# The down product of a quantised layer: one fp32 product per chunk in place of three split ones

**Profile.** How to read it: one execution, slowest core, us unless ns; L and a number is a source line. 1 busy time by engine, 2 the same in 40 slices (tenths; PEclk the granted TensorE clock), 3 DMA queues, 4 the chain that set the end, 5 groups by cost and what they waited for, 6 DMA issues and landing times.

```text
span 818.9 us, 12915 instructions
## 1 busy us (share of the span) xinstructions
PE 582.1 (71%) x3591; PEld 501.1 (61%) x3591; DVE 575.5 (70%) x1374; ACT 469.3 (57%) x1060; POOL 267.0 (33%) x269
## 2 busy tenths in 40 slices
PE   6559999999999977769400026656755879999860
PEld 6458998999899966648300014534534668777650
DVE  6789776767676655649888876787743766677762
ACT  4645665666565624549795947766432456665540
POOL 0777763001720037000000001140577720076274
PEclk9999999999999998969755558999755879999995
DMA  9939542113411022000000022000012312345342
GB/s 338 357 105 319 169 113 59 48 30 80 102 52 44 20 59 52 10 0 1 0 0 0 0 79 75 2 1 0 33 52 90 103 56 83 87 124 145 97 138 62
DMA packets 67248, 65.25 MB, mean 80 GB/s; under 512 B 8304, under 2 KB 56944, under 8 KB 67184
## 3 DMA queue, kind: packets, MB, share of 16 engines
q1 hardware_dynamic: 58992, 47.52, 18.7%
q0 software_dynamic: 8192, 16.92, 7.3%
HBM read 31.34 MB, written 33.07 MB: 79 GB/s over the span
## 4 chain that ended last, share of the span: by engine, by line
PE 44%; DVE 21%; ACT 15%; issue 7%; POOL 7%; DMA 5%; SPq 0%; POOLq 0%; DVEq 0%; ACTq 0%
PE bank L568 4%; POOL xrows L1972 4%; PE bank L556 3%; ACT gate_s L1080 3%; DMA xg<-xrows 3%; ACT gate_s L1092 3%; PE bank L547 3%; PE bank L549 3%; PE bank L548 3%; PE bank L865 3%; PE bank L591 2%; POOL xrows L1937 2%; PE bank L504 2%; PE bank L845 1%; PE bank L843 1%
## 5 line engine op out<-in xcount | busy, mean ns | idle before, releaser
L1951 POOL DMA_INDIRECT hrow<-yrows,idx x64 | 62.9, 982 | 159.6 <-DMA yrows<-ysb 141.0
L1985 POOL DMA_INDIRECT hsrow<-yrows,idx x64 | 60.7, 948 | 89.3 <-DMA yrows<-ysb 70.4
L1937 POOL DMA_INDIRECT xrows<-hrow,idx x64 | 66.3, 1036 | 40.6 <-DVE idx L1330 21.4
L568 PE MATMUL bank<-wall,hT_hi 128*128 (+1 forms) x255 | 78.4, 342 | 0.6 <-DVE wall L1295 0.6
L1972 POOL DMA_INDIRECT xrows<-hsrow,idx x64 | 62.0, 968 | 47.5 <-DVE idx L1330 28.4
L1991 POOL TENSOR_TENSOR wall<-wall_raw,wall 128x512 fp32r<-128x512 f32 x8 | 10.0, 1275 | 206.4 <-ACT wall L1165 206.4
L865 PE MATMUL bank<-wall,hT_hi 128*128 x170 | 62.0, 365 | 12.6 <-DVE hT_lo L1858 8.4
L1446 DVE SCALAR_TENSOR_TENSOR h<-bank,xg,silu 128x352 f32<-128x352 f32 x85 | 49.4, 582 | 21.8 <-ACT silu L980 18.1
L680 PE MATMUL bank<-con,tiny 128*1 128x128 f32 x5 | 1.9, 373 | 85.4 <-DVE tiny L1592 85.4
L1853 DVE TENSOR_TENSOR h<-bank,gelu 128x256 f32<-128x256 f32 x85 | 36.0, 423 | 33.6 <-ACT gelu L1233 29.5
L980 ACT ACTIVATE silu<-bank,xg 128x352 f32<-128x352 f32 x85 | 48.2, 567 | 15.8 <-PE bank L549 15.7
(11 more groups left out here) (318 smaller groups left out, 2033.7 us busy)
## 6 DMA issues: line engine op xcount, KB each, us to landing
yrows<-ysb SPq DMA_DIRECT2D x170, 64.0 KB
xrows<-zeros SPq DMA_DIRECT2D x11, 792.0 KB, 9.0
xg<-xrows SPq DMA_DIRECT2D x19, 264.0 KB, 3.0
xg<-xrows SPq DMA_DIRECT2D x19, 256.0 KB, 3.2
wall_raw<-in_w_up SPq DMA_DIRECT2D x8, 352.0 KB, 10.7
tok<-in_x SPq DMA_DIRECT2D x4, 512.0 KB, 8.7
wall_raw<-in_w SPq DMA_DIRECT2D x2, 1024.0 KB, 6.7
out<-orow SPq DMA_DIRECT2D x8, 256.0 KB, 2.2
```

What stands on the lines that cost most here:

```text
L568: last = pe.matmul(y, hT_hi[0:rows, n % 2, at], weights(n, rows, DOWN0 + 2 * P * c, 2 * P), start=(c == 0), stop=(c == 2))
L1937: nc.gpsimd.indirect_dma_start(out=xrows[c], out_offset=bass.IndirectOffsetOnAxis(ap=idx[:, k, s:s + 1], axis=0), in_=hrow[:, s, :], in_of ...
L1951: nc.gpsimd.indirect_dma_start(out=yg[:, k, s - STEP0[c], :], out_offset=None, in_=yrows[c], in_offset=bass.IndirectOffsetOnAxis(ap=idx[:, ...
L1985: nc.gpsimd.indirect_dma_start(out=yg3[q % 4][:, k, j, :], out_offset=None, in_=yrows3[c], in_offset=bass.IndirectOffsetOnAxis(ap=idx[:, k ...
```

**Starting point.**

- median of 3 runs: 817.52 us
- the profiled execution, by the clock of the device: 820.68 us
- its span in the trace: 818.9 us
- mean granted PE clock: 0.867 of full
- busy in the span: PE: 582.1 us (71%)
- DVE: 575.5 us (70%)
- ACT: 469.3 us (57%)
- POOL: 267.0 us (33%)
- the chain that ended last: PE, DVE, ACT, POOL: 44%, 21%, 15%, 7%

**Task.**

```python
def _L1_ffn_ref(x, w_gate, w_up, w_down):
    x = act_qdq(x)                                # whole numbers of 16 bits times a scale
    up = act_qdq(x @ lpbq_dequant(w_up).T)
    gate = act_qdq(x @ lpbq_dequant(w_gate).T)
    sig = fixed_qdq_u16(jax.nn.sigmoid(gate))
    gate = act_qdq(gate * sig)
    o = act_qdq(gate * up)
    return o @ lpbq_dequant(w_down).T             # the product that is changed; o has 384 columns
...
x = x + _L1_ffn_ref(_L1_cond_ref(x, ...), w_gate, w_up, w_down)
x = x + _L2_ffn_ref(_L2_cond_ref(x, cond_1024, w), rhs)
x = x + _L3_ffn_ref(_L3_cond_ref(cond_1024, x, W, b, alpha), Wg, W1, W2)
```

**Modification.** The down weights are kept unsplit in fp32 (`l1_down`), as are the rounded activations (`oq`), and one fp32 product per chunk replaces three. ACT takes the offset off chunk 0 (`first_o`); DVE takes it off chunks 1 and 2, straight from the rounded values (`rest_o`). The nine weight blocks are turned in groups of 4, 2 and 3 instead of 4, 4 and 1, and the last group has no low half.

```diff
+L1_TURNS = [range(0, 4), range(4, 6), range(6, 9)]
...
-            ("oq_hi", [P, 3, N], F32R), ("oq_lo", [P, 3, N], F32R), ("lstm_rest", [P, 640], F32)]]
+        oq, _ = [keep(n, s, d) for n, s, d in [("oq", [P, 3, N], F32), ("lstm_rest", [P, 2176], F32)]]
...
-                ("gate_s", [P, NB * 3 * N], F32), ("l1_hi", [P, 9, P], F32R), ("l1_lo", [P, 9, P], F32R),
+                ("gate_s", [P, NB * 3 * N], F32), ("l1_hi", [P, 6, P], F32R), ("l1_lo", [P, 6, P], F32R),
+                ("l1_down", [P, 3, P], F32), ("sig_s", [P, 2, 3 * N], F32)]]
...  PE, layer2
-                        pe.wait_ge(oq_lo_done, 3 * i + c + 1)
-                        product(GV[0][:, :], l1_hi[:, 6 + c, :], l1_lo[:, 6 + c, :], oq_hi[:, c, :],
-                                oq_lo[:, c, :], start=(c == 0), stop=(c == 2)).then_inc(o_mm, 1)
+                        if c == 0:
+                            pe.wait_ge(o_first_done, i + 1)
+                        else:
+                            pe.wait_ge(o_rest_done, 2 * i + c)
+                        pe.matmul(GV[0][:, :], l1_down[:, c, :], oq[:, c, :], start=(c == 0), stop=(c == 2)).then_inc(o_mm, 1)
...  ACT
-            def high_o(i, c):
-                act.wait_ge(ot_done, 3 * i + c + 1)
-                need(act, o_mm, 3 * i + c - 2)
-                nc.scalar.activation(oq_hi[:, c, :], o_int[:, c * N:(c + 1) * N], ACT.Identity,
-                                     bias=col(NMAG)).then_inc(oq_hi_done, 1)
+            def first_o(i):
+                act.wait_ge(ot_done, 3 * i + 1)
+                need(act, o_mm, 3 * i - 2)
+                nc.scalar.activation(oq[:, 0, :], o_int[:, 0:N], ACT.Identity, bias=col(NMAG)).then_inc(o_first_done, 1)
...  ACT, layer2
-                    high_o(i + 1, 0)
+                    first_o(i + 1)
...
-                if ahead:
-                    high_o(i + 1, 1)
                 if tail:
                     recur_state(i - 2, 3)
-                if ahead:
-                    high_o(i + 1, 2)
                 high_weights3(i - 1)
...  DVE
-            def low_o(i, c):
-                dve.wait_ge(oq_hi_done, 3 * i + c + 1)
-                dve.scalar_tensor_tensor(out=oq_lo[:, c, :], in0=o_int[:, c * N:(c + 1) * N], scalar=MAGIC,
-                                         in1=oq_hi[:, c, :].bitcast(F32), op0=ALU.subtract,
-                                         op1=ALU.subtract).then_inc(oq_lo_done, 1)
+            def rest_o(i, c):
+                dve.wait_ge(ot_done, 3 * i + c + 1)
+                need(dve, o_mm, 3 * i + c - 2)
+                dve.tensor_scalar(oq[:, c, :], o_int[:, c * N:(c + 1) * N], MAGIC, None, ALU.subtract).then_inc(o_rest_done, 1)
...  DVE, layer2
-                if ahead:
-                    low_o(i + 1, 0)
                 if tail:
                     recur(i - 2, 3)
...
                 if ahead:
-                    low_o(i + 1, 1)
-                    low_o(i + 1, 2)
+                    rest_o(i + 1, 1)
+                    rest_o(i + 1, 2)
```

More of the change, by code:

```diff
@@ L168, in mixer_kernel @@
             ("wx_lo", [P, N], F32R)])
-        oq_hi, oq_lo, _ = [keep(n, s, d) for n, s, d in [
-            ("oq_hi", [P, 3, N], F32R), ("oq_lo", [P, 3, N], F32R), ("lstm_rest", [P, 640], F32)]]
+        oq, _ = [keep(n, s, d) for n, s, d in [("oq", [P, 3, N], F32), ("lstm_rest", [P, 2176], F32)]]
         cell = keep("cell", [P, P])
@@ L228, in mixer_kernel @@
         layer1 = ExitStack()
-        (gate_s, l1_hi, l1_lo, sig_s) = [
+        (gate_s, l1_hi, l1_lo, l1_down, sig_s) = [
             layer1.enter_context(nc.sbuf_tensor(n, s, d)) for n, s, d in [
-                ("gate_s", [P, NB * 3 * N], F32), ("l1_hi", [P, 9, P], F32R), ("l1_lo", [P, 9, P], F32R),
-                ("sig_s", [P, 2, 3 * N], F32)]]
+                ("gate_s", [P, NB * 3 * N], F32), ("l1_hi", [P, 6, P], F32R), ("l1_lo", [P, 6, P], F32R),
+                ("l1_down", [P, 3, P], F32), ("sig_s", [P, 2, 3 * N], F32)]]
         dmod, ysT, rhs_q, lsc = [
@@ L300, in mixer_kernel @@
             sem, ["z_mm", "zt_mm", "gates_done", "gate_done", "uv_done", "cell_done", "tcell_done", "part_max"])
-        l1q_done, l1T_mm, l1_hi_done, l1_lo_done = map(sem, ["l1q_done", "l1T_mm", "l1_hi_done", "l1_lo_done"])
+        l1q_done, l1T_mm, l1_kept, l1_lo_done = map(sem, ["l1q_done", "l1T_mm", "l1_kept", "l1_lo_done"])
         prep_in, prep_mm, prep_act, wh_halved = map(
@@ L310, in mixer_kernel @@
         g2_done, o_done = map(sem, ["g2_done", "o_done"])
-        (ot_done, oq_hi_done, oq_lo_done, o_mm, x2T_done, modx_done, l2_mm, norm_done, linv_done, q2_done, q2T_mm, qT_done, acc_mm, f1_done,
+        (ot_done, o_first_done, o_rest_done, o_mm, x2T_done, modx_done, l2_mm, norm_done, linv_done, q2_done, q2T_mm, qT_done, acc_mm, f1_done,
          fT_mm, x3T_done) = map(sem, [
-             "ot_done", "oq_hi_done", "oq_lo_done", "o_mm", "x2T_done", "modx_done", "l2_mm",
+             "ot_done", "o_first_done", "o_rest_done", "o_mm", "x2T_done", "modx_done", "l2_mm",
              "norm_done", "linv_done", "q2_done", "q2T_mm",
@@ L436, in load_rows3 @@
                              xrows3[c][first * P:(first + n) * P, :].rearrange("(j p) d -> p j d", p=P)).then_inc(xg_in[r], 16)
-            sp.wait_ge(oq_lo_done, 3 * NB)
+            sp.wait_ge(o_rest_done, 2 * NB)
             load_rows3(0)
@@ L651, in turn_l1 @@
                 need(pe, l1_lo_done, b)
-                for n in range(4 * b, min(4 * b + 4, 9)):
-                    last = pe.transpose(GV[3][:, n % 4 * P:(n % 4 + 1) * P], l1_q[:, n * P:(n + 1) * P], ident)
+                for k, n in enumerate(L1_TURNS[b]):
+                    last = pe.transpose(GV[3][:, k * P:(k + 1) * P], l1_q[:, n * P:(n + 1) * P], ident)
                 last.then_inc(l1T_mm, 1)
@@ L669, in _ @@
                     if s > TURN_L1[-1]:
-                        pe.wait_ge(l1_lo_done, 3)
+                        pe.wait_ge(l1_kept, 3)
                     keep_awake(2)
@@ L693, in up_gate @@
                             xq_hi[:, b, :], xq_lo[:, b, :]).then_inc(ug_mm, 1)
-            pe.wait_ge(l1_lo_done, 3)
+            pe.wait_ge(l1_lo_done, 2)
             up_gate(0, 0)
@@ L1036, in high_l1 @@
                 act.wait_ge(l1T_mm, b + 1)
-                nc.scalar.copy(l1_hi[:, 4 * b:min(4 * b + 4, 9), :].rearrange("p n d -> p (n d)"),
-                               GV[3][:, 0:min(4, 9 - 4 * b) * P]).then_inc(l1_hi_done, 1)
+                some = L1_TURNS[b]
+                to = l1_hi[:, some.start:some.stop, :] if b < 2 else l1_down[:]
+                nc.scalar.copy(to.rearrange("p n d -> p (n d)"), GV[3][:, 0:len(some) * P]).then_inc(l1_kept, 1)
             high_x1(TAIL_PARTS[TAIL[0]])
@@ L1129, in round_o @@
             def round_o(i, c):
-                need(act, oq_lo_done, 3 * i + c - 2)
+                need(act, o_rest_done if c else o_first_done, 2 * i + c - 2 if c else i)
                 act.nop()
@@ L1212, in _ @@
                 round_o(0, c)
-                high_o(0, c)
+                if c == 1:
+                    first_o(0)
             layer2(0, middle=False, tail=False)
@@ L1557, in step_t @@
                     low_x1(TAIL_PARTS[s + 2])
-                if s - 1 in TURN_L1:
+                if s - 1 in TURN_L1[:2]:
                     low_l1(TURN_L1.index(s - 1))
             def low_l1(b):
-                dve.wait_ge(l1_hi_done, b + 1)
-                at = slice(4 * b, min(4 * b + 4, 9))
-                dve.tensor_tensor(l1_lo[:, at, :].rearrange("p n d -> p (n d)"), GV[3][:, 0:min(4, 9 - 4 * b) * P],
+                dve.wait_ge(l1_kept, b + 1)
+                at = slice(L1_TURNS[b].start, L1_TURNS[b].stop)
+                dve.tensor_tensor(l1_lo[:, at, :].rearrange("p n d -> p (n d)"), GV[3][:, 0:len(L1_TURNS[b]) * P],
                                   l1_hi[:, at, :].rearrange("p n d -> p (n d)").bitcast(F32),
@@ L1830, in layer2 @@
                 if ahead:
-                    low_o(i + 1, 1)
-                    low_o(i + 1, 2)
-            for c in range(3):
-                low_o(0, c)
+                    rest_o(i + 1, 1)
+                    rest_o(i + 1, 2)
+            for c in range(1, 3):
+                rest_o(0, c)
             layer2(0, middle=False, tail=False)
```

**After the run.** Run time went down by 0.58%.

The changed kernel takes 813.58 us (median of 17 runs, 811.67 to 816.94), the kernel before 819.49 us beside it (17 runs, 816.51 to 821.44). The medians are 5.9 us apart. The ratio of the runs is 0.9942, with a 95% interval of 0.9929 to 0.9954: 0.58% faster, about 4.7 us.

A forecast was written before the change was run, and what follows sets the result against it. The second half was taken as bound by a closed chain through ACT, DVE and PE, later blocks hidden behind POOL; four blocks at 0.9 us less 0.5 at the start gave about 3 us, 0.4%: 814.5 us, range 811.3 to 818.3.

The forecast's parts named there:

- four blocks at 0.9 us: Blocks where POOL's subtraction contends with DVE: each wins towards 0.9 us; four, less 0.5 us at the start, give about 3 us.
- DVE's last steps: Two low halves at a block's end, 2.15 us on the chain: as single-source passes they save 0.5 us beside the POOL wait.
- ACT's passes: ACT loses two 0.7 us passes a block, casts weights earlier, POOL starts about 0.7 us earlier: win rises from 0.5 towards 0.9.
- PE's price: Down product: an fp32 chunk costs 0.15 to 0.35 us more, twice that at half clock; first block loses about 0.5 us.
- the hiding: In later blocks the first two fp32 chunks fit on PE before the state returns; no size given.
- The rest stays: Beyond the summed blocks and the seventh block, the kernel keeps its time: no change.
- bound by ACT's rounding: The seventh block is limited by ACT's rounding of rows; no gain was counted for it.

**Why the prediction was right in its side and range, and where its steps missed.**

The forecast was 814.5 us, 0.4% faster, from a gain of four blocks at 0.9 us less 0.5 us for PE. Measured were 813.58 us and 0.58%. The side and the range held; the gain was under-sized, by about 1.7 us of 4.7. That the whole came so near is in part luck: inside the stage that the sum was made for, the traces gain only 1.9 us of their 7.1 (93.73 us for 95.60), and the rest arises outside it. The stage is taken here from the last spread maximum, a PE product ahead of the first changed block, to the first scatter index that DVE writes for POOL.

**The main cause.** The gain comes from the lighter passes of ACT and DVE, not from replacing three PE products with one. With these passes and the three products kept, the kernel took 0.42% less than before (ratio 0.9958, 0.9939 to 0.9977); with the fp32 product alone 0.23% more (1.0023, 1.0006 to 1.0039). In the first of these the down product's weights and low halves are not the reference's, in the second the low halves are left out of the sum. Taking either part of the passes away took the gain of the whole away. ACT's two dropped passes let it cast the expert weights 0.6 us earlier against DVE, and so POOL starts and ends its subtraction earlier, on which DVE's last steps before the recurrence wait. With those passes put back the gain was gone (1.0004); with them put back behind the casts 0.41% was there again (0.9959). DVE's form is the other part: with a two-source pass of 0.68 us in place of 0.42 the gain was gone too in the median (0.9990, 0.9964 to 1.0017), though four of its twelve times, 812.8 to 813.8 us, were those of the change. Neither showed it alone: the short pass in the old kernel gave 0.9999 (0.9982 to 1.0016), the casts moved ahead in the old kernel 0.9989 (0.9966 to 1.0012), which leaves room for a third of a per cent. DVE's third pass of each block, dropped too, was not tested by itself; in the trace before, DVE still waited 0.28 us for ACT behind it in the fifth block, so it hid there.

**DVE's last steps: right in kind.** Said was that the two passes beside POOL fall by 0.5 us, and by 0.9 with POOL earlier. The pair fell from 2.23 to 1.69 us in the timelines, and the small step on 128x4 elements ahead of it from 0.82 to 0.21 us: about 1.1 us a block together. But at the fifth block the kernel was only 2.2 us ahead: DVE's reduction of the rows started 58.27 us after the last spread maximum, against 60.51. The Trainium skill, "VectorE: DVE Perf Modes", section "Mode 2×_2P — use both read ports for one tensor", says that an fp32 subtraction of one SBUF tensor can use both read ports and run at double rate, one with two tensors not; the trace agrees, 0.42 against 0.68 us. The Trainium skill, "SBUF — State Buffer", section "Who interferes with whom", says that DVE and GpSimd block each other for a whole instruction where DVE uses that mode, and that DVE also contends with a GpSimd instruction that reads SBUF where it has two SBUF inputs. The trace agrees: the pass took 4.73 us in the one form and 4.99 in the other, beside POOL's subtraction of 4.70 and 4.96 us.

**ACT's passes: their part in the stall was right, in the whole it was weighed too low.** The prediction had POOL 0.7 us earlier and took 0.4 us a block for it, as an addition to the shorter pass. In the sixth block, the one with POOL's long subtraction, the traces show the two adding up. From DVE's fifth reduction to the end of the pass that POOL holds up it took 8.24 us before and 7.08 after:

```profile
543.56 0.69 DVE L1776 TENSOR_REDUCE lsc<-norm 128x4 f32<-128x512 f32 x1
545.24 6.56 DVE L1741 SCALAR_TENSOR_TENSOR oq_lo<-sig_s,oq_hi 128x512 fp32r<-128x512 f32 x2
```

```profile
539.15 0.69 DVE L1774 TENSOR_REDUCE lsc<-norm 128x4 f32<-128x512 f32 x1
540.22 6.01 DVE L1741 TENSOR_SCALAR oq<-sig_s 128x512 f32<-128x512 f32 x2
```

With the casts moved ahead in the old kernel it took 7.62 us and with the short pass alone 7.72; in the changed kernel with the two-source pass 7.61, with ACT's passes put back 7.68, and with them behind the casts 7.09. So each part takes 0.5 to 0.6 us off the stall, alone or together. In the whole, though, the gain was gone with either part missing, and the stall does not account for that.

**PE's price: the term that was mis-sized.** Said was 0.5 us, at the first block, with later chunks hidden before the state returns. The stretch from the last spread maximum to the first scatter index was 1.8 us longer with the fp32 product alone, and 2.4 us shorter with the three products put into the changed kernel. Both differences arise mostly in the seventh block, not in the first. The first reduction does start later, 13.86 us after the maximum for 12.66, but the regrouping alone, with the three products kept, has 14.01: before, the granted clock is back at full before the modulated product (1.16 us long), in that run it is not (2.08 us). Taken by themselves, the three chunks took 5.50 us as fp32 products and 4.5 us as split ones, both at half clock, so the 0.5 us was too low for the products and too high for what came of it. By the second reduction the loss was gone (22.56 us against 22.89). In the seventh block the granted clock is at half when two chunks stand before a state product: they are on the chain for 3.10 us, the block takes 21.69 us for 19.56, and the change falls back from 4.0 us ahead to 1.9. Where the down products of this block ran at full clock, it took 20.00 us with the fp32 product, in two traces, and 19.4 to 19.9 with three products, in five. So in this block the product costs up to 0.6 us at full clock and about 2 us at half: the hiding holds at full clock and not at half. In whole times the three products in the changed kernel are not quicker than the fp32 one, though (0.9958 beside 0.9942), so the price in the whole is shown only for the old kernel, 1.9 us.

**"The rest stays", and the seventh block "bound by ACT's rounding": missed.** The seventh block lost 2.1 us, as just told. The sixth gained 1.8 us (17.68 to 15.91 us from reduction to reduction). Of this, 1.2 us is the shorter stall. The other 0.6 us comes behind it and goes with the granted clock: from the stall's end to the next reduction it took 9.44 us before and 8.83 after. In the kernel before, the clock falls to half as DVE's stall ends, and the products behind it run slow; after, the half clock falls into the stall. These are stretches of before and then after, from 4 us ahead of the stall's end to 8 us behind it (us from to, length, busy us of PE, PEld, DVE, ACT and POOL, granted clock, DMA):

```profile
547.80:551.80 4.00, 0.09 (x1) 0.00 (x0) 4.00 (x2) 0.06 (x1) 3.45 (x1) 0.72 0.00 0
551.80:555.80 4.00, 3.02 (x11) 2.51 (x11) 2.07 (x6) 3.20 (x7) 0.00 (x0) 0.50 0.00 0
555.80:559.80 4.00, 2.42 (x20) 1.89 (x19) 3.01 (x7) 3.08 (x7) 0.00 (x0) 0.92 0.00 0
```

```profile
542.20:546.20 4.00, 4.00 (x10) 2.13 (x10) 4.00 (x2) 0.64 (x2) 3.74 (x1) 0.50 0.00 0
546.20:550.20 4.00, 2.82 (x11) 1.32 (x10) 2.56 (x7) 3.35 (x8) 0.00 (x0) 0.97 0.00 0
550.20:554.20 4.00, 2.00 (x18) 1.77 (x18) 2.43 (x7) 2.52 (x6) 0.00 (x0) 1.00 0.01 4
```

In the last 4 us of the stall PE was busy for 0.09 us before, and ran slow products all through them after. The kernel with ACT's passes put back has the low clock behind the stall for longer, and took 18.74 us for this block:

```profile
544.20:548.20 4.00, 0.51 (x2) 0.00 (x0) 4.00 (x2) 0.58 (x2) 3.69 (x1) 0.88 0.00 0
548.20:552.20 4.00, 3.05 (x8) 1.91 (x9) 1.67 (x5) 3.23 (x7) 0.00 (x0) 0.50 0.00 0
552.20:556.20 4.00, 2.96 (x17) 2.67 (x16) 2.27 (x5) 2.10 (x5) 0.00 (x0) 0.50 0.02 4
```

Of the 2.8 us that it lost there against the change, 0.6 us is its longer stall and 2.2 us (11.06 for 8.83) comes behind the stall. The short pass in the old kernel has the same picture, 0.50 over the 8 us behind its stall and 10.71 us for that part. So a term that the prediction did not have, where the granted clock falls, is here as large as the ones that it had. No run set the clock's fall apart from the passes, so what moves it is not shown.

**What stays open.** Outside the changed stage the two traces of the change are 2.2 and 2.9 us ahead at its start and 3.1 and 2.9 us shorter from the first scatter index to the end. No instruction was changed there but the turning of the weights, and regrouping it alone gave nothing (1.0003). Both differences also turn up without a cause in the code: with nothing but the product changed the stage started at 481.10 us, before at 483.05, and with nothing but the regrouping the last part took 237.54 us, before 240.25. In the last layer the difference goes with the granted clock, 0.82 and 0.83 before, 0.91 and 0.89 after, over stretches of the same length, in which the traces have 279 PE instructions before and 300 after:

```profile
626.33:660.00 33.67, 27.83 (x135) 22.15 (x135) 20.14 (x72) 17.89 (x45) 25.45 (x28) 0.82 0.28 87
660.00:690.00 30.00, 26.33 (x144) 21.84 (x145) 21.30 (x67) 15.57 (x49) 0.77 (x1) 0.83 0.23 64
```

```profile
622.02:655.70 33.68, 27.36 (x143) 21.41 (x144) 21.99 (x78) 18.65 (x48) 25.45 (x28) 0.91 0.28 89
655.70:685.70 30.00, 26.98 (x157) 22.67 (x156) 21.12 (x67) 16.25 (x50) 0.74 (x1) 0.89 0.26 74
```

Over all eleven traces the last part lay between 237.0 and 241.7 us and the start between 480.2 and 483.3 us. How much of the 4.7 us the change brings about outside the stage, by where it leaves the clock, and how much chance brings, is not settled: the traces of a kernel are one or two, and its runs spread over 5 us.

**What to carry to other kernels.**

When a pass is taken off an engine that is not the bottleneck, ask what stands behind it in that engine's order: here it was a cast that released POOL, and POOL's subtraction stalled DVE just ahead of the recurrence. Before an fp32 product replaces split ones, price it at half clock too, since what hides at full clock came onto the chain at half. Where whole times spread by half a per cent with the clock, compare marks inside the stage as well, block by block and with the granted clock beside each, before a difference is put down to an instruction: the first block here was 1.2 us later after the change, and equally late with the old products once its clock stayed low. Do not count a difference of a stage that was not changed.

**What the runs showed of the hardware that was not expected.**

- An fp32 product of 128x512 is two records, and a pair for one chunk took 0.9 to 1.0 us at full clock and 1.7 to 1.8 at half (six records in 5.50 us); three fp32r products of the same chunk took 0.8 us at full clock and 1.4 at half. One fp32 product is dearer than three fp32r ones.
- Beside POOL's subtraction of 128x2048 elements, DVE's pass on 128x512 took 4.73 us as a single-source and 4.99 us as a two-source operation, and POOL's instruction 4.70 and 4.96 us: the stall lasts about as long as POOL's instruction, in either form.
- The granted clock behind DVE's long stall sorts the eleven traces into three groups. From the stall's end to the next reduction it took 8.8 us where the clock was at full (0.98 to 1.00 over the first 4 us), 9.4 to 9.5 where it was low in part of that time, and 10.7 to 11.1 where it was at 0.50 for 8 us.
- Two traces of the change, of executions of 813.64 and 812.99 us, repeat the stretch from the last spread maximum to the first scatter index to 0.01 us (93.73 and 93.74 us), falls of the clock included.
